# A low-pass mixing layer on 8 cores: first-layer sums added for both tiles of a pair at once, with PSUM banks divided three to one

**Profile.** How to read it: one execution, slowest core, us unless ns; L and a number is a source line. 1 busy time by engine, 2 the same in 40 slices (tenths; PEclk the granted TensorE clock), 3 DMA queues, 4 the chain that set the end, 5 groups by cost and what they waited for, 6 DMA issues and landing times.

```text
span 297.1 us, 4417 instructions; the slowest of 8 cores (287.6 to 297.1 us)
## 1 busy us (share of the span) xinstructions
PE 273.9 (92%) x1554; PEld 246.9 (83%) x1554; DVE 231.0 (78%) x409; ACT 134.0 (45%) x250; POOL 56.0 (19%) x74
## 2 busy tenths in 40 slices
PE   6589999939999499999999999999989999999994
PEld 5589999939999499788898989898769988888883
DVE  2589989657998248888998888996665888878873
ACT  3557677367665338313373536674205822111100
POOL 0004335644542300000030212341400000000000
PEclk9799999978999979999999999999999999999999
DMA  6999999988387500179999989795766056666667
GB/s 142 291 285 293 299 275 242 283 284 181 117 267 170 124 2 0 66 252 282 295 336 321 305 293 330 193 250 139 192 190 225 0 194 230 222 230 236 232 229 235
DMA packets 44326, 64.86 MB, mean 218 GB/s; under 512 B 11280, under 2 KB 39312, under 8 KB 43792
## 3 DMA queue, kind: packets, MB, share of 16 engines
q1 hardware_dynamic: 26896, 58.29, 64.2%
q10 hardware_dynamic: 17408, 6.30, 8.8%
HBM read 33.12 MB, written 31.46 MB: 217 GB/s over the span
## 4 chain that ended last, share of the span: by engine, by line
PE 51%; DMA 23%; DVE 11%; SPq 5%; ACT 4%; issue 3%; ACTq 1%; DVEq 0%
DMA rows_rest<-filt 16%; PE ps_o L372 8%; PE ps_o L390 7%; PE ps_o L398 7%; PE ps_o L391 7%; PE ps_o L399 7%; PE ps_o L406 6%; PE ps_h L333 6%; DVE xlo L568 5%; DMA x<-xt_dram 4%; DMA cols_rest<-rows_rest 3%; SPq L258 3%; PE ps_h L334 3%; DVE hid_lo L589 2%; ACT xhi L447 2%
## 5 line engine op out<-in xcount | busy, mean ns | idle before, releaser
L333 PE MATMUL ps_h<-w1s,xhi 128*128 128x384 f32 x384 | 114.9, 366 | 4.1 <-DVE xlo L642 3.9
L334 PE MATMUL ps_h<-w1s,xlo 128*128 128x192 f32 x384 | 97.5, 254 | 0.0
L634 DVE SCALAR_TENSOR_TENSOR x<-ps_o,b_cols,x 128x512 f32<-128x512 f32 x96 | 69.3, 747 | 17.9 <-PE ps_o L406 17.7
L333 PEld LDWEIGHTS ps_h<-w1s,xhi 128*128 128x128 f32 x384 | 74.1, 193 | 5.5 <-DVE w1s L640 4.6
L334 PEld LDWEIGHTS ps_h<-w1s,xlo 128*128 128x128 f32 x384 | 75.2, 196 | 0.1
L568 DVE TENSOR_TENSOR xlo<-x,xhi 128x768 fp32r<-128x768 f32 (+1 forms) x65 | 63.5, 979 | 9.4 <-ACT xhi L447 9.3
L447 ACT ACTIVATE xhi<-x 128x768 fp32r<-128x768 f32 (+1 forms) x65 | 52.3, 815 | 20.2 <-PE ps_h L334 10.6
L696 POOL TENSOR_TENSOR diff<-hid 128x192 f32<-128x192 f32 x30 | 23.3, 776 | 130.9 <-ACT hid L455 130.9
L390 PE MATMUL ps_o<-y_rest,w_hi 128*128 128x512 f32 x96 | 38.4, 400 | 0.3 <-DVE x L634 0.3
L398 PE MATMUL ps_o<-y_hi,w_hi 128*128 128x512 f32 x96 | 38.1, 397 | 0.0
L391 PE MATMUL ps_o<-y_rest,w_lo 128*128 128x512 f32 x96 | 38.0, 396 | 0.0
(11 more groups left out here) (46 smaller groups left out, 262.7 us busy)
## 6 DMA issues: line engine op xcount, KB each, us to landing
x<-xt_dram SPq DMA_DIRECT2D x30, 768.0 KB, 8.1
out_dram<-x SPq DMA_DIRECT2D x30, 768.0 KB, 5.1
rows<-filt ACTq DMA_DIRECT2D x32, 128.0 KB, 4.9
cols<-rows SPq DMA_DIRECT2D x12, 256.0 KB, 7.9
rows_rest<-filt ACTq DMA_DIRECT2D x32, 64.0 KB, 5.8
cols_rest<-rows_rest SPq DMA_DIRECT2D x12, 128.0 KB, 8.4
out_dram<-x SPq DMA_DIRECT2D x6, 256.0 KB, 3.0
x<-xt_dram SPq DMA_DIRECT2D x3, 384.0 KB, 8.3
```

Of the source, the lines that this page charges most:

```text
L333: nc.tensor.matmul(h[:, 0:2 * D], hi, w1s[:, k, :], start=k == 0, stop=False)
L334: ins = nc.tensor.matmul(h[:, D:2 * D], lo, w1s[:, k, 0:D], start=False, stop=k == KC - 1)
L634: nc.vector.scalar_tensor_tensor(x_unit, ps_o[u % O_BANKS][:].rearrange("p (t n) -> p t n", t=GTILES), b2_cols[:, k:k + 1], x_unit, ALU.ad ...
```

**Starting point.**

| | before |
|---|---|
| time, median of 3 runs | 301.15 us (300.14 to 303.3) |
| the profiled execution: its time, span of its slowest core | 298.94 us, 297.1 us |
| spans of the 8 cores | 287.6 to 297.1 us |
| busy: TensorE, its weight loads, VectorE, ScalarE, GpSimd | 273.9, 246.9, 231.0, 134.0, 56.0 us |
| mean TensorE clock granted to the slowest core | 0.977 of full speed |
| longest wait of the filter product (L346) for hid_lo (L589) | 4.5 us |
| longest wait of the H filter (L372) for the columns' DMA | 4.3 us |

**Computes.**

```python
def fft_low(x):                      # keeps the 32 x 32 lowest frequencies of each 64 x 64 channel
    xb = jnp.transpose(x, (0, 3, 2, 1))
    fft = jnp.fft.fftshift(jnp.fft.fft2(xb, norm='forward'), axes=(-2, -1)) * mask
    inv = jnp.abs(jnp.fft.ifft2(jnp.fft.ifftshift(fft, axes=(-2, -1)), norm='forward').real)
    return jnp.transpose(inv, (0, 3, 2, 1))

# x: (16, 64, 64, 768) f32; W1: (192, 768); W2: (768, 192)
xs = jnp.einsum('bhwc,dc->bhwd', x, W1) + b1
xs = jax.nn.gelu(xs, approximate=False)
xs = fft_low(xs)
xs = jnp.einsum('bhwd,cd->bhwc', xs, W2) + b2
return x + xs
```

**Patch.** VectorE's `hid_tile`, called once a tile, becomes `hid_pair`, called once a pair when both tiles' products are done. The two tiles lie in neighbouring banks of a ring of three, so one addition covers both, except in every third pair, whose banks are the last and the first: there the additions stay one a tile. Ps_f has one bank instead of two, so a filter product waits until the pair before has been copied out. ScalarE copies ps_f ahead of the first x tile's xhi instead of behind it. VectorE makes hid_lo of the pair before ahead of the sums and behind the first x tile's xlo, instead of between the sums of a tile. The corner sums of image 0 are taken within pair 18 instead of behind pair 17.

```diff
@@ -47,13 +47,14 @@
 X_SLOTS = 10
 X_TILES = 4
 O_BANKS = 4
+H_BANKS = 3
 HALF = KC // 2
 
 
 
 
 ORDER = (
-    [("A", a) for a in range(PAIRS + 2)] + [("C", 0)] + [("A", a) for a in range(PAIRS + 2, PAIRS + 4)] + [("Y", 0)] + [("B", b, 0, KC) for b in range(4)]
+    [("A", a) for a in range(PAIRS + 4)] + [("Y", 0)] + [("B", b, 0, KC) for b in range(4)]
     + [("A", 20), ("A", 21), ("B", 4, 0, KC), ("A", 22), ("A", 23), ("B", 5, 0, KC)]
     + [("A", a) for a in range(24, ALL_PAIRS)]
     + [("B", 6, 0, 2), ("F", 0), ("B", 6, 2, KC), ("C", 1), ("B", 7, 0, KC - 2), ("Y", 1), ("B", 7, KC - 2, KC)]
@@ -95,6 +96,7 @@
 WARM_UPS = 10
 CONSTS = 6
 X_AHEAD = 4
+CORNER_IN = PAIRS + 2
 W2_AFTER, W2_IN = 6, 7
 COLS_AFTER = {12: 0, 16: 1}
 
@@ -151,9 +153,9 @@
         fwf = early[:, KC * D:KC * D + P]
         w2f = late[:, 0:2 * C].rearrange("p (b c) -> p b c", b=2)
 
-        ps_h = [ctx.enter_context(nc.psum_tensor(f"ps_h{n}", [P, 512], F32)) for n in range(2)]
-        ps_f = [ctx.enter_context(nc.psum_tensor(f"ps_f{n}", [P, 512], F32)) for n in range(2)]
-        ps_corner = ps_f[1][:, 2 * D:2 * D + 3 * CORNER]
+        ps_h = ctx.enter_context(nc.psum_tensor("ps_h", [P, H_BANKS, 512], F32))
+        ps_f = ctx.enter_context(nc.psum_tensor("ps_f", [P, 512], F32))
+        ps_corner = ps_f[:, 2 * D:2 * D + 3 * CORNER]
         ps_o = [ctx.enter_context(nc.psum_tensor(f"ps_o{n}", [P, GTOK], F32)) for n in range(O_BANKS)]
 
         s_w1 = [sem(f"w1_loaded{n}") for n in range(2)]
@@ -315,15 +317,15 @@
                 pe.wait_ge(s_zero, 1)
                 zeros = y_hi[:, 0, :, :, :].rearrange("p t w n -> p (t w n)")
                 for _ in range(WARM_UPS):
-                    nc.tensor.matmul(ps_f[1][:], zeros[:, 0:P], zeros, start=True, stop=True)
+                    nc.tensor.matmul(ps_f[:], zeros[:, 0:P], zeros, start=True, stop=True)
 
             def mm1(t):
 
                 if t >= HALVED:
                     pe.wait_ge(s_xlo, x_splits(t))
-                if t >= 2:
-                    pe.wait_ge(s_pre, t - 1)
-                h = ps_h[t % 2]
+                if t >= H_BANKS:
+                    pe.wait_ge(s_pre, (t - H_BANKS) // 2 + 1)
+                h = ps_h[:, t % H_BANKS, :]
                 for k in range(KC):
                     if t == 0 and k % HALF == 0:
                         pe.wait_ge(s_w1lo, k // HALF + 1)
@@ -338,21 +340,21 @@
                 if a == 0:
                     pe.wait_ge(s_fwlo, 1)
                 pe.wait_ge(s_hlo, a + 1)
-                if a >= 2:
-                    pe.wait_ge(s_fs, a - 1)
+                if a >= 1:
+                    pe.wait_ge(s_fs, a)
                 if a == PAIRS + 1:
                     pe.wait_ge(s_corner, 1)
                 hi, lo = (m[:, a % 2, :, :].rearrange("p t d -> p (t d)") for m in (hid_hi, hid_lo))
-                nc.tensor.matmul(ps_f[a % 2][:, 0:2 * D], fw_hi[:], hi, start=True, stop=False)
-                nc.tensor.matmul(ps_f[a % 2][:, 0:2 * D], fw_lo[:], hi, start=False, stop=False)
-                nc.tensor.matmul(ps_f[a % 2][:, 0:2 * D], fw_hi[:], lo, start=False, stop=True).then_inc(s_f, 1)
+                nc.tensor.matmul(ps_f[:, 0:2 * D], fw_hi[:], hi, start=True, stop=False)
+                nc.tensor.matmul(ps_f[:, 0:2 * D], fw_lo[:], hi, start=False, stop=False)
+                nc.tensor.matmul(ps_f[:, 0:2 * D], fw_hi[:], lo, start=False, stop=True).then_inc(s_f, 1)
 
             def corner_sums(i):
 
                 pe.wait_ge(s_twice, i + 1)
                 if i == 0:
                     pe.wait_ge(s_const, 16 * CONSTS)
-                pe.wait_ge(s_fs, PAIRS * (i + 1))
+                pe.wait_ge(s_fs, (PAIRS + 1, ALL_PAIRS)[i])
                 nc.tensor.matmul(ps_corner[:, 0:CORNER], corner_acc[:, 0:P], fc[:, 0, :], start=True, stop=True)
                 nc.tensor.matmul(ps_corner[:, CORNER:3 * CORNER], corner_acc[:, P:P + 2 * DR],
                                  fc[:, 1:3, :].rearrange("p v n -> p (v n)"), start=True, stop=True).then_inc(s_cmm, 1)
@@ -409,6 +411,8 @@
             for step, n, *blocks in ORDER:
                 if step == "A":
                     mm1(2 * n)
+                    if n == CORNER_IN:
+                        corner_sums(0)
                     mm1(2 * n + 1)
                     if n >= 1:
                         filter_w_pair(n - 1)
@@ -447,7 +451,7 @@
                     nc.scalar.activation(xhi[:, t % X_TILES, k, :], x_tile(t)[:, k, :], ACT.Copy).then_inc(s_xhi, 1)
 
             def gelu_pair(a):
-                act.wait_ge(s_pre, 2 * a + 2)
+                act.wait_ge(s_pre, a + 1)
                 if a >= 2:
                     act.wait_ge(s_f, a - 1)
                 pre = hid[:, a % 2, :, :]
@@ -458,7 +462,7 @@
                 act.wait_ge(s_f, a + 1)
                 if a >= FILT_SLOTS:
                     act.wait_ge(s_fw[a % FILT_SLOTS], 2 * 16 * (a // FILT_SLOTS))
-                nc.scalar.activation(filt[:, a % FILT_SLOTS, :, :].rearrange("p t d -> p (t d)"), ps_f[a % 2][:, 0:2 * D], ACT.Copy).then_inc(s_fs, 1)
+                nc.scalar.activation(filt[:, a % FILT_SLOTS, :, :].rearrange("p t d -> p (t d)"), ps_f[:, 0:2 * D], ACT.Copy).then_inc(s_fs, 1)
 
             def write_rows(a):
                 act.wait_ge(s_fs, a + 1)
@@ -518,10 +522,10 @@
             for step, n, *blocks in ORDER:
                 if step == "A":
                     ahead = tiles_in(n)
+                    if n >= 2:
+                        stage_filtered(n - 2)
                     for t in ahead[:1]:
                         split_x(t)
-                    if n >= 2:
-                        stage_filtered(n - 2)
                     if n == PAIRS + 1:
                         write_rows(n - 2)
                     for t in ahead[1:]:
@@ -568,19 +572,25 @@
                     nc.vector.tensor_tensor(xlo[:, t % X_TILES, k, :], x_tile(t)[:, k, :], xhi[:, t % X_TILES, k, :].bitcast(F32),
                                             ALU.subtract).then_inc(s_xlo, 1)
 
-            def hid_tile(t):
-
-                dve.wait_ge(s_m1, t + 1)
-                if t == 0:
+            def hid_pair(a):
+
+                dve.wait_ge(s_m1, 2 * a + 2)
+                if a == 0:
                     dve.wait_ge(s_b1, 16)
-                if t % 2 == 0 and t >= 4:
-                    dve.wait_ge(s_acc, t // 2 - 1)
-                h = hid[:, t // 2 % 2, t % 2, :]
-                nc.vector.tensor_tensor(h, ps_h[t % 2][:, D:2 * D], b1_rows[:], ALU.add).then_inc(s_sum, 1)
-                if t % 2 == 0 and t >= 2 and t // 2 - 1 not in LO_IN_B.values():
-                    hid_lo_pair(t // 2 - 1)
-                dve.wait_ge(s_sum, t + 1)
-                nc.vector.tensor_tensor(h, ps_h[t % 2][:, 0:D], h, ALU.add).then_inc(s_pre, 1)
+                if a >= 2:
+                    dve.wait_ge(s_acc, a - 1)
+                first = 2 * a % H_BANKS
+                parts = (0, 1) if first == H_BANKS - 1 else (slice(0, 2),)
+                for n in parts:
+                    h, bank = (hid[:, a % 2, n, :], (first + n) % H_BANKS) if len(parts) == 2 else (hid[:, a % 2, :, :], slice(first, first + 2))
+                    b1_both = b1_rows[:] if len(parts) == 2 else b1_rows[:].unsqueeze(1).broadcast_to([P, 2, D])
+                    ins = nc.vector.tensor_tensor(h, ps_h[:, bank, D:2 * D], b1_both, ALU.add)
+                ins.then_inc(s_sum, 1)
+                dve.wait_ge(s_sum, a + 1)
+                for n in parts:
+                    h, bank = (hid[:, a % 2, n, :], (first + n) % H_BANKS) if len(parts) == 2 else (hid[:, a % 2, :, :], slice(first, first + 2))
+                    ins = nc.vector.tensor_tensor(h, ps_h[:, bank, 0:D], h, ALU.add)
+                ins.then_inc(s_pre, 1)
 
             def hid_lo_pair(a):
                 dve.wait_ge(s_gelu, a + 1)
@@ -641,7 +651,6 @@
                 dve.wait_ge(s_xhi, n + 1)
                 nc.vector.tensor_tensor(xlo[:, 0, k, :], x_tile(0)[:, k, :], xhi[:, 0, k, :].bitcast(F32), ALU.subtract).then_inc(s_xlo, 1)
             split_x(1)
-            hid_tile(0)
             split_x(2)
             dve.wait_ge(s_fwhi, 1)
             nc.vector.tensor_tensor(fw_lo[:], fwf, fw_hi[:].bitcast(F32), ALU.subtract).then_inc(s_fwlo, 1)
@@ -649,11 +658,13 @@
             for step, n, *blocks in ORDER:
                 if step == "A":
                     ahead = tiles_in(n)
-                    if n > 0:
-                        hid_tile(2 * n)
                     for t in ahead[:1]:
                         split_x(t)
-                    hid_tile(2 * n + 1)
+                    if n >= 1 and n - 1 not in LO_IN_B.values():
+                        hid_lo_pair(n - 1)
+                    if n == CORNER_IN:
+                        take_corner(0)
+                    hid_pair(n)
                     for t in ahead[1:]:
                         split_x(t)
                     if n == ALL_PAIRS - 1:
```

**Effect.** Change in run time: +4.9%.

| | before | after |
|---|---|---|
| time, median of 6 runs each on the same chip | 302.01 us | 316.66 us (315.63 to 317.52) |
| ratio to before, 95% interval | | 1.049 (1.044 to 1.054) |
| span of the slowest core in the profiled execution | 297.1 us | 313.6 us |
| spans of the 8 cores, their mean | 287.6 to 297.1, 292.3 us | 309.9 to 313.6, 312.1 us |

The change makes the kernel slower by 4.9%. Medians are of all executions of a kernel, while ratios leave out those in which one die ran longer at a lower granted clock. First come lines of the profile's page of the kernel after: span, busy time, and the groups of xlo (L572) and of the filter product (L348). Behind the first bar of a group stand its busy time and the mean ns of one, behind the second the idle time ahead of it on its engine and what ended that.

The account below looks back on a forecast made before the run. TensorE paced stage one at 4.0 us a pair; the change was to make a 4.9 us ring the bound. Terms +14, -4, -2, +8 and +2 gave +18 at most, taken as +16: 317 us, range 307 to 327.

Parts of the forecast that it names:

- the ring: Stage one: additions, gelu, eviction, xhi, xlo, hid_lo follow one another once a pair, about 4.9 us against TensorE's 4.0.
- the first 20 pairs: Stage one, image 0: about 16 of 20 pairs lengthen by 0.9 us each, +14, before about 4 is given back.
- The wait for the columns: Ahead of the inverse transform: this 4.3 us wait shrinks by about 2 us as the last pairs are slower.
- The turn: One round from gelu through the two wide additions: about 4.9 us, 5.0 where four narrow additions stay; old about 3.5.
- the slow stretch: 60 to 80 us, pairs at about 6 us with lower clock and a wait: gives back about 4 us.
- Pairs 20 to 23: Pairs run in twos between output groups: +2 us, with the output groups unchanged.
- Pairs 24 to 31: The last pairs of stage one's work, after the twos between output groups: +8 us.
- The total: Whole kernel: +18 us at most, taken as +16 since some waits may hide more; 317 us, slower 0.87.
- The strongest other way: Stage one: ScalarE and VectorE run ahead, TensorE keeps 4.0 us a pair; about 296 us, faster 0.08.

**Why the prediction came out near the measured time, and which terms were off.**

The prediction was 317 us (307 to 327) with slower at 87%; measured were 316.66 us, 4.9% over before. The direction, the cause and the total held; several terms of the sum did not, and they cancelled in part.

**Main cause: the change puts eviction and hid_lo into a ring that goes round once a pair.** Additions of pair n, gelu, eviction (ScalarE's copy of the filter product out of PSUM), xhi (ScalarE's rounded part of an x tile), xlo and hid_lo (VectorE's rests of the x tile and of the gelu's result), additions of pair n+1: in the kernel after, these follow one another without a gap in 4.67 us, one turn, while TensorE alone needs 3.9 to 4.0 us a pair. What shows it is the kernel with hid_lo put back ahead of xlo and the eviction put back behind xhi, everything else of the change kept: a turn of 3.90 us and 302.68 us, ratio 0.999 (0.993 to 1.005) to the kernel before. VectorE was busy for 5.9 us less with the change, and its idle time ahead of xlo rose from 9.4 to 37.3 us. The wide additions count only by what they take off the ring: 4.67 us a turn instead of the 4.80 us where they stay narrow.

**The wide additions and the three banks are not the cause.** They are all in that 302.68 us kernel, whose eight cores had a mean span of 294.7 us over the executions that the ratio uses, against 294.4 us for the kernel before. Nor is the single filter bank: the kernel before with only it, the early eviction and the moved corner sums took 303.63 us, ratio 1.007 (1.002 to 1.011).

**A second limit, which the forecast did not see, lies right under the ring.** With both orders put back the first 20 pairs took 84.1 us (mean of the cores), not the 77.1 us of before: TensorE waited up to 8.2 us on a core for the eviction of its only filter bank, and that eviction waited for the DMA out of filt. The wait for the columns, which shrank from 4.0 us to nothing, and the stages behind it gave that back. So the two orders account for 10.3 of the 17.3 us that these pairs lost. The 7.0 us that stay go with the bank by these waits, and in part with the corner sums in pair 18; no run takes them apart, and they rest on one profiled execution of each kernel.

**The turn: 4.9 us forecast, 4.67 us measured (4.80 with narrow additions).** The sum took xlo at 1.0 us and hid_lo at 0.6 us, near their mean busy times before (1.04 and 0.67 us), where from start to start they took 0.95 and 0.47 us: instructions that follow each other on VectorE overlap by about 0.1 us in the trace (hid_lo is busy for 0.55 us and the addition starts after 0.47). A ring has to be summed from starts, as the timeline gives them.

**Missed: slower turns.** While the second layer's weights w2 are split, six turns took 5.2 to 5.5 us and one 4.9 us: ScalarE's copy for them (w_hi) stands in the ring (0.31 us), and xlo meets GpSimd's subtraction for them (w_lo, 0.39 us more). With GpSimd's corner operations cut short these turns took 4.91 us beside plain ones of 4.61, so that the copy alone was left. The turn with the corner sums took 5.5 us, against 4.5 before. The forecast had one turn for all pairs. With the plain turn too long and these left out, the mean turn over the first 20 pairs, 94.4 / 19 = 4.97 us, came out next to 4.9; that agreement is luck.

**The first 20 pairs: +10 us forecast (14 less the 4 of the slow stretch), +17.3 us measured as the mean of the cores.** The failing step is the slow stretch between 60 and 80 us. It was read from the one core whose span was longest and where a stall of 4.5 us stood: 39 x-tile products at a granted clock of 0.83 there, but 59 to 63 at 1.00 on each of the other seven in the same 20 us. On that core the 20 pairs took 82.4 us before, but 77.1 us on the mean core, so the other cores had nothing of it to give back. The rest of the gap is the count of turns: 19 lie between these two gelus, where the forecast lengthened 16.

**The wait of the H filter for the columns' DMA: 2 us forecast to come back, 4.9 us measured** (the filter's start went from 4.0 us behind the gelu of pair 19 to 0.9 us ahead of it, mean of the cores), and 1.2 us more up to pair 20. Stretched last pairs give the data more time to arrive, as forecast, by more than was put down.

**Pairs 20 to 23: +2 us forecast, +3.6 measured. Pairs 24 to 31: +8 forecast, +5.3 measured.** The +8 is what eight turns at 4.9 less 3.9 us give; from pair 24 to pair 31 there are seven, and the kernel before had slower ones among them too: 29.5 us for the seven, 4.2 us each.

**The total.** The mean span of the cores rose by 19.8 us (292.3 to 312.1), the slowest by 16.5 us (297.1 to 313.6), and the medians of the times by 14.7 us. The metric is the slowest core, and before, that core was 4.8 us over the mean; after, 1.5 us. With the longer turn the cores lie closer together, within 3.7 us instead of 9.5 us; the likely reason is that the slack beside TensorE's pace takes up a single core's disturbances. With hid_lo alone put back (turns of 4.58 us) the first 20 pairs took 86.6 or 86.7 us on all eight cores, with both orders put back (3.90 us) 78.0 to 89.0 us. The forecast of +16 us thus met the slowest core's +16.5 us partly by luck: the mean core lost 3.8 us more than that, and the terms above missed in both directions.

**The strongest other way, that ScalarE and VectorE run ahead and hide the ring, did not happen,** and could not: the gelu needs the additions of its own pair, and these stand behind hid_lo of the pair before, so neither engine can be more than one pair ahead. The changed kernel has 25 waits of the filter product for hid_lo where the kernel before had 4.

**What to carry to other kernels.**

Before an operation is moved or merged to save an engine's time, close the loop: start at an operation, go to what releases it and to what stands ahead of it in its engine's order until the same operation of the iteration before is reached, and add up starts from the timeline. If that sum is over the busiest engine's time for one iteration, expect the loop to run at the sum, as here; saved busy time then counts only by what it takes off the ring. An operation whose result is needed one step later belongs into the time in which its engine waits for another. Sum also for iterations that carry extra work, and read the loss from all cores, not from the slowest alone. And when a ring is opened, look for what stood behind it: a time that is back where it was can hide a stage that is still slower, as the first 20 pairs here.

**What the runs showed of the hardware that was not expected.**

An xlo of VectorE (128x768, both inputs in SBUF) takes 0.95 us, but 1.40 to 1.42 us when it starts just after one of GpSimd's tensor operations has started, as in the w2 turns of the changed kernel and in the runs with hid_lo or the eviction put back alone. With both put back, xlo starts in the last 0.3 us of GpSimd's subtraction and ahead of its addition: it takes 1.09 us, and the addition behind it 1.19 us instead of 0.60. With GpSimd's operations cut to 8 columns (0.20 us) xlo took 0.96 us in the same place. So moving the eviction behind xhi gained 2.3 us (not clear of noise) with GpSimd in the way, and 6.9 us with its operations cut short: a step shortened in front of a collision is given back in it. The Trainium skill, page "SBUF — State Buffer", section "Who interferes with whom", states that a VectorE instruction with two SBUF inputs contends with a GpSimd instruction that reads SBUF, and that issue order, not the shape of the operation, decides which of them blocks. The traces agree: where the two start together the later one is drawn out, by 0.45 us (xlo) or 0.59 us (GpSimd's addition).
